# Token embedding by table look-up: index rows replicated over partitions by DMA instead of by TensorE, and what moves with it

### What is the reference?

```python
# 32 x 128 = 4096 tokens, six index arrays, tables of 64, 64, 128, 128, 64, 4 rows x 16
combined = concatenate([E_et[x], E_fc[i1], E_sc[i2], E_of[i3], E_tt[i4], E_rc[i5]], -1)   # 96 features
h = layer_norm(combined @ w_eff.T + b) * gamma + beta        # ternary weights, D = 64
s = layernorm(h)                                             # attention: 8 heads, linear, causal within 128 tokens
h = h + sum_heads((s Q_h s.T * tril) @ (s E_h.T))
x = layernorm(h)                                             # experts: top 2 of 8, GELU, hidden 128
h = h + sum_e gate_e * (gelu(xn @ W1[e] + b1[e]) @ W2[e] + b2[e])   # xn = layernorm(x) * g + b
```

### What was edited?

The six index arrays are loaded with 16 partitions each, cast to bf16 by GpSimd, stored to a DRAM scratch, and read back with each row broadcast over the partitions of its table, in five blocks of 1, 1, 2, 2 and 2 groups (six transfers a block, 30 in all). The replicated rows lie in the memory of `hid` and `gateb`, which are free at that time. `spread_idx`, the selection matrix and the ScalarE copies go. A comparison takes 1024 columns (two chunks). `look_up` takes the chunks in the order in which they arrive. ScalarE does two of the four steps that split `tab`. The transfers of `Q` go to the ScalarE queue, and the weights follow the index blocks. `fold_beta` is issued in the first attention step.

```diff
+            for n, a in enumerate(idx):
+                sp.dma_start(idx_i[16 * n:16 * n + 16, :], a.rearrange("(a b) s -> a (b s)", a=16)).then_inc(s_idx, 16)
             sp.wait_ge(emb_zero, 1)
             for n in range(3, 6):
                 load_table(sp, n)
-            for n, a in enumerate(idx):
-                sp.dma_start(idx_i[n:n + 1, :], a.rearrange("(a b) s -> a (b s)", a=1)).then_inc(s_idx, 16)
...
+            sp.wait_ge(idx_ready, 1)
+            sp.dma_start(idx_d.rearrange("n (a x) -> (n a) x", a=16), idx_h[:, :]).then_inc(s_idx_d, 16)
+            sp.wait_ge(s_idx_d, 16)
+
+            def spread_tokens(b):
+                x = slice(BLOCK[b][0] * GC, BLOCK[b][1] * GC)
+                for k in range(2):
+                    for n, j in TOKENS[k]:
+                        r, rows = place[n][1], tables[n].shape[0]
+                        sp.dma_start(token[k][r:r + rows, j, x],
+                                     idx_d[n:n + 1, x].broadcast_to([rows, x.stop - x.start])).then_inc(s_token[k][b], 16)
+
+            sp.wait_ge(token_zero, 1)
+            spread_tokens(0)
+            spread_tokens(1)
+            spread_tokens(2)
             sp.dma_start(gam[:, :], gamma.rearrange("(a n) -> a n", a=1).broadcast_to([P, D])).then_inc(s_gam, 16)
             sp.dma_start(bet[:, :], beta.rearrange("(a n) -> a n", a=1).broadcast_to([P, D])).then_inc(s_gam, 16)
+            spread_tokens(3)
+            spread_tokens(4)
...
-            def one_hot(g, u):
-                for c in range(NC):
-                    if c == 0:
-                        dve.wait_ge(spread, g * NC + 1)
-                        src = bank[0][:, :]
-                    else:
-                        dve.wait_ge(copied, g * 3 + c)
-                        src = idx_c[:, u, c, :]
-                    dve.tensor_scalar(hot[:, u, c, :], src, row_id[:, c:c + 1], None, ALU.is_equal).then_inc(hot_ready, 1)
...
+            def one_hot(g, u, k):
+                j = 2 - 2 * k
+                dve.wait_ge(s_token[k][block_of[g]], 16 * len(TOKENS[k]))
+                dve.tensor_scalar(hot[:, u, j:j + 2, :], token[k][:, :, g * GC:(g + 1) * GC], row_id[:, 1 - k:2 - k],
+                                  None, ALU.is_equal).then_inc(hot_ready, 1)
...
-            for i in range(1, NG // 2 - 1):
-                pe.wait_ge(idx_more, i)
-                for u in range(2):
-                    spread_idx(i * 2 + u)
-                    fold_z(i * 2 + u - 2, u)
-                    look_up(i * 2 + u - 1, 1 - u)
...
+            for g in range(1, NG):
+                look_up(g, g % 2)
+                fold_z(g - 1, (g - 1) % 2)
...
-                if not first:
+                if first:
+                    fold_beta()
+                else:
                     mix(g - 1)
...
             stay_warm(4)
-            fold_beta()
             turn(0)
```

More of the change, by code:

```diff
@@ L57, in lm_tower @@
     place = [(0, 0), (0, 64), (1, 0), (2, 0), (3, 0), (3, 64)]
-    half_row = [0, 1, 2, 2, 3, 3, 4, 5]
+    CHUNK = [0, 3, 1, 2]
+    TOKENS = [[(2, 0), (3, 1)], [(0, 0), (1, 0), (4, 1), (5, 1)]]
+    BLOCK = [(0, 1), (1, 2), (2, 4), (4, 6), (6, 8)]
+    block_of = [0, 1, 2, 2, 3, 3, 4, 4]
     with ExitStack() as ctx:
@@ L75, in lm_tower @@
         ones = sb("ones", [P, P])
-        sel = sb("sel", [96, NC * P], BF16)
-        row_i = sb("row_i", [P, NC], I32)
-        row_id = sb("row_id", [P, NC])
+        row_i = sb("row_i", [P, 2], I32)
+        row_id = sb("row_id", [P, 2])
         rank = sb("rank", [P, NX])
@@ L82, in lm_tower @@
         hid = sb("hid", [P, NX, GC])
-        idx_i = hid[0:6, :, :].rearrange("p e t -> p (e t)").bitcast(I32)
-        idx_b = sb("idx_b", [96, N], BF16)
+        gateb = sb("gateb", [P, 2, 4, GC])
+        token = [a[:, :, :].rearrange("p e t -> p (e t)").bitcast(BF16).rearrange("p (c n) -> p c n", n=N)
+                 for a in (hid, gateb[:, :, :, :].rearrange("p u k t -> p (u k) t"))]
+        idx_i = sb("idx_i", [96, N // 16], I32)
+        idx_h = sb("idx_h", [96, N // 16], BF16)
+        idx_d = nc.dram_tensor("idx_d", [6, N], BF16, kind="Internal").ap()
         emb = sb("emb", [P, NC, KW + 1])
@@ L145, in lm_tower @@
         zT = sb("zT", [P, 2, GC])
-        idx_c = sb("idx_c", [P, 2, NC, GC], BF16)
         s32 = sb("s32", [P, 2, TG, D])
@@ L157, in lm_tower @@
         x16 = sb("x16", [P, 2, TG, 2, D], F16)
-        gateb = sb("gateb", [P, 2, 4, GC])
         gy = sb("gy", [P, 2, 4, GC])
@@ L181, in lm_tower @@
         once = sb("once", [P, NT // 2])
+        s_token = [[sem(f"s_token{k}{n}") for n in range(5)] for k in range(2)]
+        s_idx_d = sem("s_idx_d"); s_w2 = sem("s_w2")
         s_idx = sem("s_idx"); s_q = sem("s_q"); s_w = sem("s_w"); s_emb = sem("s_emb"); s_wgt = sem("s_wgt")
@@ L187, in lm_tower @@
         s_ones = sem("s_ones"); s_pool = sem("s_pool"); pool_step = sem("pool_step")
-        s_sel = sem("s_sel"); s_id = sem("s_id"); s_amax = sem("s_amax"); pool_h = sem("pool_h")
+        s_row = sem("s_row"); s_id = sem("s_id"); s_amax = sem("s_amax"); pool_h = sem("pool_h")
         emb_zero = sem("emb_zero"); dve_setup = sem("dve_setup")
@@ L192, in lm_tower @@
         pe_embT = sem("pe_embT"); embT_ready = sem("embT_ready"); pe_tab = sem("pe_tab")
-        tab_ready = sem("tab_ready"); idx_zero = sem("idx_zero"); idx_ready = sem("idx_ready")
-        idx_more = sem("idx_more"); fold_ready = sem("fold_ready")
+        tab_ready = sem("tab_ready"); idx_ready = sem("idx_ready")
+        token_zero = sem("token_zero"); tab_hi = sem("tab_hi"); tab_rest = sem("tab_rest"); fold_ready = sem("fold_ready")
         s_peak = sem("s_peak"); peak_turned = sem("peak_turned"); peak_spread = sem("peak_spread"); diag_ready = sem("diag_ready")
@@ L199, in lm_tower @@
         q_hi_ready = sem("q_hi_ready"); w1_hi_ready = sem("w1_hi_ready")
-        spread = sem("spread"); copied = sem("copied"); hot_ready = sem("hot_ready")
+        hot_ready = sem("hot_ready")
         zt_done = sem("zt_done"); zT_read = sem("zT_read"); z_done = sem("z_done"); z_read = sem("z_read")
@@ L230, in lm_tower @@
         block = ctx.enter_context(nc.Block())
-        N_WGT = 16 * 12
+        N_WGT = 16 * 11
         ROUTE = 17
@@ L262, in _ @@
                 load_table(sp, n)
-            for n, a in enumerate(idx):
-                sp.dma_start(idx_i[n:n + 1, :], a.rearrange("(a b) s -> a (b s)", a=1)).then_inc(s_idx, 16)
-            sp.dma_start(q_raw[0:D, :, :], Q.rearrange("h i j -> i h j")).then_inc(s_q, 16)
-            sp.dma_start(q_raw[D:P, :, :], Q.rearrange("h i j -> i h j")).then_inc(s_q, 16)
+            sp.wait_ge(idx_ready, 1)
[12 more added lines that the diff above has]
+            spread_tokens(2)
             sp.dma_start(gam[:, :], gamma.rearrange("(a n) -> a n", a=1).broadcast_to([P, D])).then_inc(s_gam, 16)
             sp.dma_start(bet[:, :], beta.rearrange("(a n) -> a n", a=1).broadcast_to([P, D])).then_inc(s_gam, 16)
+            spread_tokens(3)
+            spread_tokens(4)
             sp.dma_start(e_raw[:, :, :], E.rearrange("h i j -> i h j")).then_inc(s_wgt, 16)
@@ L276, in _ @@
             sp.dma_start(br_raw[:, :], br.rearrange("(a n) -> a n", a=1)).then_inc(s_wgt, 16)
-            sp.dma_start(w2[:, :, :], W2.rearrange("e f d -> f e d")).then_inc(s_wgt, 16)
             sp.dma_start(b2_raw[:, :], b2.rearrange("(k a) d -> k (a d)", a=2)).then_inc(s_wgt, 16)
+            sp.dma_start(w2[:, :, :], W2.rearrange("e f d -> f e d")).then_inc(s_w2, 16)
             out_v = out.rearrange("(g t) p d -> p g t d", t=TG)
@@ L333, in _ @@
             pool.sem_inc(s_id, 1)
[L334 to L340, removed]
+            link(pool.iota(row_i[:, :], pattern=[[0, 2]], base=0, channel_multiplier=1))
+            link(pool.iota(row_i[64:P, 0:1], pattern=[[0, 1]], base=0, channel_multiplier=1))
+            pool.sem_inc(s_row, 1)
+            pool.wait_ge(s_idx, 96)
+            pool.tensor_copy(idx_h[:, :], idx_i[:, :]).then_inc(idx_ready, 1)
             link(pool.memset(fold[:, :], 0.0))
@@ L345, in _ @@
             link(pool.tensor_copy(ident16[:, :], ident[:, :]))
[L347 to L354, removed]
             pool.wait_ge(s_peak, 1)
-            pool.wait_ge(idx_more, 1)
             pool.partition_all_reduce(peak_all[:, 0:1], peak[:, 0:1], P, RMAX).then_inc(s_amax, 1)
             pool.wait_ge(s_amax, 1)
[L360 to L363, removed]
             link(pool.memset(causal[:, :], 1.0))
@@ L509, in row @@
                 return a.rearrange("p a d -> p (a d)")
-            dve.memset(idx_b[:, :].bitcast(I32), 0).then_inc(idx_zero, 1)
+            dve.memset(token[1][64:P, 1, :].bitcast(I32), 0).then_inc(token_zero, 1)
             dve.wait_ge(emb_zero, 1)
@@ L529, in _ @@
             dve.tensor_copy(wT[0:KW, :], bank[5][0:KW, 0:D]).then_inc(embT_ready, 1)
-            dve.wait_ge(s_sel, 1)
+            dve.wait_ge(s_row, 1)
             link(dve.tensor_copy(row_id[:, :], row_i[:, :]))
```

(105 more changed lines are left out.)

### Where does the old version spend its time?

The page is one execution under the profiler, slowest core; times in us unless marked ns, Lnnn a source line. Parts: engine busy times, 40 slices in busy tenths (PEclk is TensorE's granted clock), DMA queues, the critical chain, the costliest instruction groups (busy, mean ns, idle before and its releaser), DMA issues.

```text
span 236.6 us, 3970 instructions
## 1 busy us (share of the span) xinstructions
PE 218.4 (92%) x1242; PEld 92.0 (39%) x1242; DVE 176.9 (75%) x465; ACT 136.8 (58%) x246; POOL 80.1 (34%) x187
## 2 busy tenths in 40 slices
PE   7999998676979999999998999999799899999995
PEld 7834556541314242333324232442253242332324
DVE  5378789958988787888696889558859957965563
ACT  2377782163755555555556763677757676667560
POOL 5423027007344453536369918528400000000000
PEclk9999999769999999999999999999999999999998
DMA  0460000000000000000000000006557235435501
GB/s 18 108 113 0 4 3 3 0 0 0 0 3 1 0 0 3 0 0 0 4 0 4 1 0 0 3 6 183 177 148 200 63 132 151 120 110 150 147 0 44
DMA packets 14709, 11.23 MB, mean 47 GB/s; under 512 B 9295, under 2 KB 10587, under 8 KB 14683
## 3 DMA queue, kind: packets, MB, share of 16 engines
q1 hardware_dynamic: 14302, 10.94, 16.9%
q10 hardware_dynamic: 386, 0.04, 0.1%
HBM read 9.80 MB, written 1.18 MB: 46 GB/s over the span
## 4 chain that ended last, share of the span: by engine, by line
PE 68%; DVE 18%; ACT 4%; issue 4%; DMA 2%; SPq 2%; ACTq 0%; POOL 0%; DVEq 0%; POOLq 0%
PE bank L1274 12%; PE bank L1261 8%; PE bank L1424 8%; PE bank L1246 7%; PE bank L1320 7%; PE bank L1284 5%; PE bank L1292 4%; DVE gy L865 3%; PE bank L1148 3%; PE bank L1179 3%; PE bank L1433 2%; PE bank L1201 2%; PE bank L1188 2%; PE bank L1237 2%; SPq L297 2%
## 5 line engine op out<-in xcount | busy, mean ns | idle before, releaser
L1112 ACT ACTIVATE hid<-bank,b_f,down 128x512 f32<-128x512 f32 x64 | 46.7, 773 | 18.5 <-PE bank L1320 18.5
L678 DVE TENSOR_TENSOR om<-bank,causal_q 128x512 f32<-128x512 f32 x64 | 40.8, 681 | 6.2 <-PE bank L1261 6.2
L865 DVE SCALAR_TENSOR_TENSOR gy<-bank,b_f,gateb 128x512 f32<-128x512 f32 x32 | 23.8, 747 | 15.5 <-PE bank L1424 15.3
L1424 PE MATMUL bank<-hid,w 128*64 128x512 f32 x128 | 34.5, 617 | 0.2 <-ACT hid L1112 0.2
L1015 ACT ACTIVATE qh<-bank 128x512 f16<-128x512 f32 x32 | 19.1, 596 | 23.2 <-PE bank L1246 23.2
L1274 PE MATMUL bank<-om,s 128*64 128x512 f32 x128 | 31.2, 606 | 0.0
L706 DVE TENSOR_TENSOR ql<-bank,qh 128x512 f16<-128x512 f32 x32 | 22.1, 690 | 11.6 <-ACT qh L1015 11.3
L1320 PE MATMUL bank<-xT,w_hi 128*128 128x512 f16 x64 | 24.5, 383 | 0.0
L1320 PE MATMUL bank<-xT,w_lo 128*128 128x512 f16 x64 | 24.3, 379 | 0.0
L1261 PE MATMUL bank<-qh,sTm 64*128 64x512 f16 x64 | 22.0, 379 | 2.1 <-DVE ql L706 1.3
L1020 ACT ACTIVATE aT<-bank 128x512 f32<-128x512 f32 x32 | 19.1, 598 | 8.2 <-PE bank L1274 8.1
(11 more groups left out here) (221 smaller groups left out, 394.8 us busy)
## 6 DMA issues: line engine op xcount, KB each, us to landing
gateb<-gate_d SPq DMA_DIRECT2D x64, 128.0 KB, 3.0
out_dram<-res SPq DMA_DIRECT2D x8, 128.0 KB, 1.9
w_raw<-in_L_ffn_W_dram SPq DMA_DIRECT2D x2, 256.0 KB
q_raw<-in_L_attn_Q_dram SPq DMA_DIRECT2D x2, 128.0 KB, 3.9
w<-in_L_ffn_W_dram SPq DMA_DIRECT2D x1, 256.0 KB
e_raw<-in_L_attn_E_dram SPq DMA_DIRECT2D x1, 128.0 KB
gate_d<-gT SPq DMA_DIRECT2D x4, 32.0 KB, 2.1
hid<-in_itok_BS_dram SPq DMA_DIRECT2D x5, 16.0 KB
```

What stands on the lines that cost most here:

```text
L678: dve.tensor_tensor(om8[:, n, :, :], bank[OM_BANK[n % 4]][:, :].rearrange("p (h t) -> p h t", t=P), causal_q[:, :].unsqueeze(1).broadcast_ ...
L865: dve.scalar_tensor_tensor(out=gy[:, u, k, :], in0=bank[3 + k][:, :], scalar=b2_f[:, k:k + 1], in1=gateb[:, u, k, :], op0=ALU.add, op1=ALU ...
L1112: act.activation(hid[:, e, :], bank[e % 2][:, :], ACT.Gelu, bias=b1_f[:, e:e + 1], scale=down[:, 1:2]).then_inc(hid_ready, 1)
L1424: mm = pe.matmul(bank[3 + k][o:o + D, :], w2[:, 2 * k + par, :], hid[:, 2 * k + par, :], start=True, stop=True)
```

### How fast was the old version?

| | before |
|---|---|
| median of 3 runs | 236.09 us (236.08 to 238.6) |
| profiled execution: time, span | 238.34 us, 236.6 us |
| PE busy | 218.4 us (92%) |
| DVE busy | 176.9 us (75%) |
| ACT busy | 136.8 us (58%) |
| POOL busy | 80.1 us (34%) |
| mean granted TensorE clock | 0.983 |

### What was expected?

The prediction took the queue of index broadcasts to set the embedding's pace: 1.2 us gained, about 1.7 given back by `fold_beta`, +0.5 us in sum, less 1 us for sooner landings; 235.6 us, range 232.5 to 239.5.

### What happened to the run time?

New time over old: 1.022, so slower.

The changed kernel took 242.92 us against 237.04 us for the kernel before in the same rounds (medians of four), a ratio of 1.022 with a 95% interval of 1.012 to 1.032. It is slower, and outside the range given. Executions of one and the same kernel differ by some 2 us here (those of the kernel before lie near 236.0 or near 238.3); medians are of all executions, ratios of those within 1.5% of a kernel's fastest.

A forecast was written before the change was run, and what follows sets the result against it.

The forecast's parts named there:

- the prediction's sum: Whole kernel: 1.2 us gained before normalising, about 1.7 given back by `fold_beta`, +0.5 us; sooner landings 1 us the other way.
- the pace of the queue: Embedding: one queue of broadcasts sets the pace, blocks landing at about 15, 19, 23, 28 and 31.5 us.
- The two terms behind these times: Index queue: issue at 0.63 us per transfer from about 8.7 us, and landing 3.0 us after each.
- a saving of 1.04 us of TensorE work per group: Embedding: four replicating products per group go, some 7 us over eight groups, not expected to arrive.
- the sum took TensorE at full clock in the embedding: Embedding: TensorE needs 2.3 us per group; VectorE starts normalising group 0 at about 36.3 us instead of 37.5.
- the sentence on the slower side: Embedding: TensorE waits three us, its clock falls, broadcasts saturate transfer engines, last block at 35 us; 240 us. Slower by over 2%: 0.13.
- a wait for `q_hi`: Embedding's end: VectorE goes from batched moments and last comparison to `q_lo`, normalising at about 36.3 us; no such wait named.
- its term: First attention step: `fold_beta` takes 3.27 us where the pause is only 1.51, giving back about 1.7 us.

### Why was the prediction wrong?

**The main cause.** TensorE ran at half clock where the prediction's sum had it at full clock, and `fold_beta` was moved into a pause shorter than itself. In the traces the changed kernel is 5.62 us behind at the first copy of `rT` (74.59 against 68.97 us), and the distance stays to the end. 3.16 us of it arise before the first normalisation, where TensorE now waits for index rows and the granted clock is 0.50 to 0.56 from 20 to 30 us; 2.46 us arise in the first attention step, 1.67 by `fold_beta` itself and 0.79 behind it, at half clock again. Products whose result nobody reads, put into TensorE's pauses in both places, and `fold_beta` back in its old place brought the kernel to 239.48 us, where in the same rounds the changed kernel took 244.39 and the kernel before 236.25: 4.9 of the 8.1 us.

The times do not share this out between the two. With 18 such products in the look-ups alone the ratio to the kernel before was 1.018, with `fold_beta` alone back 1.006, with both 1.005, against 1.022 of the changed kernel. Only putting `fold_beta` back is clear of noise there; what the half clock in the look-ups costs is read from single traces. From the comparison that waits for the third block to the last comparison there pass 15.11 us in the changed kernel, and 11.90, 12.37 and 12.52 in the three traces in which such products kept the clock at 1.00. So the half clock costs 2.6 to 3.2 us there. With `fold_beta` alone back, in an execution with a shorter stretch at half clock, it was 13.46.

**Right in its result, partly by luck: the pace of the queue.** The prediction put the landing of the five blocks at about 15, 19, 23, 28 and 31.5 us and expected no gain from the products that go. The comparisons that waited for a block started at 15.39, 18.81 and 22.94 us, and with the clock kept up at 27.73 and 32.25. The two terms behind these times were both off, in opposite directions: the last issue of the blocks ended at 26.04 us, where the sum had about 28.5, and a transfer took 4.5 to 6.4 us to land (medians) and not 3.0. At best, with the clock kept and `fold_beta` back, the normalisation started at 37.14 us, 0.33 before the old kernel and not 1.2, so a saving of 1.04 us of TensorE work per group came to almost nothing. The queue alone can cost more: in another trace with the clock up, the third block came at 25.29 us and the normalisation at 39.73.

**Wrong: the sum took TensorE at full clock in the embedding.** This is the step that failed. "VectorE starts normalising group 0 at about 36.3 us" rested on 2.3 us of TensorE per group. TensorE was busy for 2.78 of the 6 us from 14 to 20 us, waiting for rows between short bursts, and then the clock was at half. The next two groups took 4.87 us (some waiting for the third block in it) and 4.60 us, where one took 2.45 us once the clock was back, and the normalisation started at 40.63 us, 4.3 later than forecast. The old kernel held 1.00 there, with TensorE busy for 10.00 of 10 us, its replicating products among the work. The fall of the clock was named only in the sentence on the slower side, and tied to a last block at 35 us; it needed no such late block. The comparison at 28.77 us waited for nothing, so half clock and not the queue set the pace by then. The Trainium skill, TensorE: Matmul & The Clock Gate, section "HAM oscillation", describes a fall of this kind: matmul bursts with waits for transfers between them put the array back to half clock. The trace agrees in kind, but the waits of the page's example are longer than the pauses here, of which the longest ahead of a weight load was 1.98 us.

**Left out: a wait for `q_hi`.** The prediction let VectorE go from the last comparison to `q_lo` without a pause. In the new order ScalarE forms `q_hi` later, and VectorE waited 0.88 us for it in the changed kernel, between the last comparison and the normalisation. No run changed this order, so what the wait costs is not shown.

**Right in its term, without the clock behind it: `fold_beta`.** The prediction took its 3.27 us less the pause of 1.51, some 1.7 us. The projection behind it started 1.78 us later when `fold_beta` alone was moved in the old kernel, and 1.67 later, counted from the first attention product, in the changed one: the wait was sized well. The whole step lost 2.44 and 2.46 us. What the term lacks is again the clock. `fold_beta` is 3.3 us of products with 1 to 64 columns; TensorE counts as busy in it, and still the clock stood at 0.50 right behind it, and the next projection took 0.61 us instead of 0.38. But with the DMA rows the clock fell in this step without `fold_beta` too: with it back in its old place the step still took 24.97 and 25.13 us, against 23.49 in the old kernel. Eight more products without a reader took the fall away, and the step took 23.48 us. Why the clock fell is not settled, since TensorE was as busy ahead of it (3.35 us of 6) as in the old kernel (3.36 of 6), which kept 1.00.

**Right, but of no use: less work on the other engines.** VectorE lost 9 us and ScalarE 12 us of busy time. A comparison of 1024 columns out of SBUF (bf16) took 0.49 us, where one of 512 columns out of PSUM (fp32) took 0.75. But neither engine's work set the pace of that phase.

**Left open.** Why the third block landed anywhere from 22.8 to 25.3 us in runs with the same transfers was not tried, nor why the stretch at half clock is of different length from one execution to the next. By the times, `fold_beta` back in its old place gives 3 to 4 us; in the step that it left, the traces show 0.98 and 1.20 us of that, and the rest is not accounted for.

### What carries over to other kernels?

Work that is taken off TensorE may have been what kept its clock up: when the sum leaves it to wait for data between bursts, price the whole stretch at half clock before counting any saving, and look for the granted clock first in the trace after. A busy share is no proof either: small products (1 to 64 columns) were followed by half clock while the engine showed busy, and of two stretches with the same busy share one kept its clock and the other did not. And a move into a pause is worth the length of the pause only: 3.3 us of products moved out of a pause that was free, into one of 1.5 us, cost 2.4 us, 1.8 by their length and the rest at half clock. One trace a kernel is thin evidence for shares of a few us, where the clock falls differently in each execution: a trace of a kernel whose look-ups had not been touched started normalising 2 us earlier.

### What did the runs show of the hardware?

- In the changed kernel the clock fell after pauses of at most 2 us each, with TensorE busy for 2.8 us of the 6 before. 18 products of 128 columns in those pauses held it at 1.00 from 20 to 30 us in each of three traces.
- Broadcasts out of DRAM of 256 KB (128 partitions, 2 KB rows) had a median of 6.4 us from issue to landing with the queue full, those of 128 KB 4.5 us; in the expert phase of the kernel before, 128 KB to 64 partitions took 3.0 us, with the transfer engines at a share of 0.53. In the changed kernel the transfer engines were at a share of 1.0 or more from 24 to 32 us, at 205 to 318 GB/s.
- From the issue of a store of 48 KB to DRAM to the issue of the first transfer that reads it back there passed 1.9 us (5.99 to 7.84 us); the store took 1.8 us to land. The Trainium skill, DMA: Bandwidth & Descriptors, section "Anatomy of one DMA", gives about 2 us fixed per transfer, mostly for the receipt of the write, for a path that GpSimd issues. This transfer was issued by SyncE, and its 1.8 us lie near that.
